# Query weights split in the feed-forward's drain, w1 made ternary during the first attention, second group projected a step earlier

**Trace summary.** The page is one execution under the profiler, slowest core; times in us unless marked ns, Lnnn a source line. Parts: engine busy times, 40 slices in busy tenths (PEclk is TensorE's granted clock), DMA queues, the critical chain, the costliest instruction groups (busy, mean ns, idle before and its releaser), DMA issues.

```text
span 2662.7 us, 43249 instructions
## 1 busy us (share of the span) xinstructions
PE 2260.8 (85%) x14710; PEld 1162.7 (44%) x14919; DVE 1520.0 (57%) x2400; ACT 1035.7 (39%) x1629; POOL 1271.5 (48%) x1076
## 2 busy tenths in 40 slices
PE   8799964666767589999996699999999999999990
PEld 5477742233333245555553344444444444444440
DVE  4599976988889467887788532232323322332226
ACT  2366647898898444555553111111111111111110
POOL 0367643687788522555567640150633703361205
PEclk9799997888888789999998799999999999999995
DMA  6400013345437624445554553353645633554437
GB/s 245 150 1 2 2 65 130 130 180 190 152 131 276 217 53 85 106 106 116 111 134 138 153 132 69 76 150 67 159 113 118 161 75 102 122 148 119 122 68 276
DMA packets 475070, 329.64 MB, mean 124 GB/s; under 512 B 382362, under 2 KB 385434, under 8 KB 474426
## 3 DMA queue, kind: packets, MB, share of 16 engines
q1 hardware_dynamic: 451898, 248.15, 34.7%
q0 software_dynamic: 23040, 79.72, 9.3%
HBM read 101.77 MB, written 136.64 MB: 90 GB/s over the span
## 4 chain that ended last, share of the span: by engine, by line
PE 53%; DVE 6%; issue 3%; POOL 2%; ACT 2%; DMA 1%; SPq 0%; POOLq 0%; ACTq 0%; DVEq 0%
PE e_gate_up L2242 27%; PE e_out L2255 14%; PE a_ring L1018 5%; PE a_out L1064 5%; DVE a_run L1371 1%; DVE weights L1271 1%; PE a_ring L974 1%; DVE a_top L1278 1%; PE a_ring L1052 1%; ACT a_xn L1116 0%; DMA e_mid<-sorted_y,plan_y_rows 0%; DVE a_total L1291 0%; PE a_scores L1035 0%; POOL e_mid_t L2182 0%; ACT weights L1144 0%
## 5 line engine op out<-in xcount | busy, mean ns | idle before, releaser
L2242 PE MATMUL e_gate_up<-weights,keys 128*128 x3337 | 745.0, 380 | 16.7 <-DMA keys<-sorted_x 13.0
L2306 DVE TENSOR_TENSOR e_mid<-e_gate,e_gate_up 128x512 f32<-128x512 f32 x142 | 97.6, 687 | 762.0 <-ACT e_gate L2281 762.0
L2242 PEld LDWEIGHTS e_gate_up<-weights,keys 128*128 128x128 bf16 x3408 | 334.0, 98 | 416.1 <-issue 15.4
L2255 PE MATMUL e_out<-weights,e_mid_t 128*128 x1668 | 377.5, 379 | 5.8 <-issue 1.7
L2281 ACT ACTIVATE e_gate<-e_gate_up 128x512 f32<-128x512 f32 x142 | 84.8, 597 | 640.5 <-PE e_gate_up L2242 640.5
L2255 PEld LDWEIGHTS e_out<-weights,e_mid_t 128*128 128x128 bf16 x1704 | 166.7, 98 | 205.5 <-issue 5.4
L1602 POOL TENSOR_TENSOR f_y<-f_y,f_side 128x512 f32<-128x512 f32 x128 | 186.9, 1460 | 141.2 <-DVE f_y L1885 141.2
L2140 POOL TENSOR_TENSOR e_token<-e_token 1x1 f32<-1x1 f32 x6 | 1.1, 183 | 506.8 <-PE e_out L2255 506.8
L1664 PE MATMUL f_product<-f_xq_t,f_w 128*128 128x512 bf16 x490 | 151.8, 440 | 60.0 <-DVE f_padded L1880 54.2
L2147 POOL TENSOR_TENSOR weights<-raw_weights,weights 128x1024 bf16<-128x1024 f32 x88 | 190.3, 2162 | 7.4
L942 POOL TENSOR_TENSOR a_e<-a_e,a_total 128x616 f32<-128x616 f32 x64 | 76.5, 1216 | 220.1 <-DVE a_total L1293 220.1
(11 more groups left out here) (307 smaller groups left out, 3960.3 us busy)
## 6 DMA issues: line engine op xcount, KB each, us to landing
sorted_x<-f_zero_row SPq DMA_DIRECT2D x8, 8448.0 KB, 24.6
raw_weights<-in_w POOLq DMA_DIRECT2D x88, 512.0 KB, 4.2
sorted_y<-f_zero_row SPq DMA_DIRECT2D x1, 18176.0 KB, 72.1
sorted_y<-e_y_rows SPq DMA_DIRECT2D x71, 256.0 KB, 2.3
x<-in_x SPq DMA_DIRECT2D x4, 2048.0 KB, 20.6
out<-x SPq DMA_DIRECT2D x32, 256.0 KB, 4.6
hidden<-in_w_t SPq DMA_DIRECT2D x1, 4096.0 KB, 17.1
f_second_hidden<-in_w_t SPq DMA_DIRECT2D x1, 4096.0 KB, 13.3
```

Of the source, the lines that this page charges most:

```text
L2242: last = nc.tensor.matmul(gate_up[half][:, part, :], x_t[:, u, a, k, :], plan.weights13[:, bass.ds(expert % 2, 1), b, k, col:col + 512], s ...
L2255: last = nc.tensor.matmul(out[:, :], mid_t[:, u, j // (MC // 2), a, j % (MC // 2), :], plan.weights2[:, bass.ds(expert % 2, 1), b, j, :], ...
L2306: nc.vector.tensor_tensor(mid[:, half, :], gate[:, half, :], gate_up[half][:, 1, :], ALU.mult).then_inc(mid_made, 1)
```

**Starting point.**

| what | value |
|---|---|
| median of 3 runs | 2663.77 us (2662.48 to 2665.22) |
| profiled execution | 2664.55 us, span 2662.7 us |
| PE busy | 2260.8 us, 85% |
| DVE busy | 1520.0 us, 57% |
| ACT busy | 1035.7 us, 39% |
| POOL busy | 1271.5 us, 48% |

**Reference program.**

```python
x = x + attention0(ctx, ctx, layernorm(x), mask)      # 16 heads of 32, masked softmax, output weights and bias
x = x + ffn0(layernorm(x))      # w1 and w2 ternary by their mean |w|; activations rounded to 8 bits;
                                # w1, depthwise convolution of 3 taps, silu, w2
x = x + attention1(layernorm(x), ctx, ctx)            # Wq, bq; 16 heads of 64; softmax; Wo
x = x + moe(layernorm(x))       # router, best 2 of 8 experts, silu(gate) * up, second matrix

def weight_quant(w):
    scale = 1.0 / clip(mean(abs(w)), 1e-05)
    return clip(round(w * scale), -1, 1) / scale
```

**Change tried.** The transposed query weights of the second attention are fetched in the feed-forward's block, into the hidden tile of the even groups once the last even group is used, and split there by ScalarE and GpSimd; GpSimd splits the last two of the four parts at the start of the second attention. The second group's four tiles are turned in step 0 and projected in steps 1 and 2. The sum of |w1| and its ternary form are made in the first attention by ScalarE, in eighths of 128x1024 elements, two pieces in a step: eight sums (steps 3 to 6) and four passes of eight (from step 9). Several tiles now share the memory of the expert weights (`weights13`). Cut:

```diff
 def attention0(...):
+            def w1_sum(k):
+                ...
+                nc.scalar.activation(w1_flat.bitcast(F32)[:, k % 4 * n:(k % 4 + 1) * n], eighth(k), ACT.Abs,
+                                     accum_out=sums[:, k:k + 1]).then_inc(w1_passed, 1)
+            def w1_pass(k):
+                i = k // EIGHTHS
+                part = eighth(k)
+                bias = constants[:, i:i + 1]          # MAGIC, 1 - MAGIC, 2, 1
+                ...
+                if i == 0:
+                    last = nc.scalar.activation(part, part, ACT.Identity, bias=bias, scale=w1_scale[:, 1:2])
+                elif i == 1:
+                    last = nc.scalar.activation(part, part, ACT.Relu, bias=bias)
+                elif i == 2:
+                    last = nc.scalar.activation(part, part, ACT.Relu, bias=bias, scale=-1.0)
+                else:
+                    n = part.shape[1]
+                    last = nc.scalar.activation(w1_flat[:, k % EIGHTHS * n:(k % EIGHTHS + 1) * n], part, ACT.Identity,
+                                                bias=bias, scale=-1.0)
+                last.then_inc(w1_passed, 1)
+            def w1_step(step, i):
+                if 0 <= 2 * (step - SUM_STEP) + i < EIGHTHS:
+                    w1_sum(2 * (step - SUM_STEP) + i)
+                if 0 <= 2 * (step - PASS_STEP) + i < PASSES * EIGHTHS:
+                    w1_pass(2 * (step - PASS_STEP) + i)
...
                 if step + 1 < NT:
                     turned(step + 1)
+                w1_step(step, 0)
                 if step < NT:
                     exponential(step, 1)
...
                     flipped(step - 1, 2)
                     flipped(step - 1, 3)
+                w1_step(step, 1)
 def attention1(...):
         def turns(step):
             b, i = divmod(step, TPS)
+            if b == 0:
+                return range(TPS, 2 * TPS) if i == 0 else ()
             return range(TPS * (b + 1) + 2 * i, TPS * (b + 1) + 2 * i + 2) if i < 2 and b + 1 < B else ()
         def projections(step):
             b, i = divmod(step, TPS)
+            if b == 0:
+                return range(CH // 2 * (i - 1), CH // 2 * i) if 1 <= i <= 2 else ()
             return range(CH // 2 * (i - 2), CH // 2 * (i - 1)) if i >= 2 and b + 1 < B else ()
@@ sync
-            sp.dma_start(raw_q, w["wq_t"].rearrange("(k p) n -> p k n", p=P)).then_inc(wq_in, 16)
@@ gpsimd
+            for k in range(KD // 2, KD):
+                nc.gpsimd.tensor_tensor(wq[:, 1, k, :], raw_q[:, k, :], wq[:, 0, k, :], ALU.subtract
+                                        ).then_inc(w["wq_low"], 1)
@@ scalar
-            act.wait_ge(wq_in, 16)
-            for k in range(KD):
-                nc.scalar.activation(wq[:, 0, k, :], raw_q[:, k, :], ACT.Copy).then_inc(weights_high, 1)
...
+                    norm(("turn", TPS + c // 2))
-            norm(("turn", TPS))
-            norm(("turn", TPS + 1))
@@ vector
-            for k in range(KD):
-                dve.wait_ge(weights_high, k + 1)
-                nc.vector.tensor_tensor(wq[:, 1, k, :], raw_q[:, k, :], wq[:, 0, k, :], ALU.subtract
-                                        ).then_inc(weights_low, 1)
...   # the loop over projected_rest(0, c) and the split of wo now stand behind the small copies of constants
 def ffn(...):
@@ sync
+            sp.wait_ge(hq_used, N - HC)
+            sp.dma_start(raw_q, w["wq_t"].rearrange("(k p) n -> p k n", p=P)).then_inc(w["wq_in"], 16)
@@ gpsimd
+            for k in range(KD // 2):
+                pool.wait_ge(w["wq_high"], k + 1)
+                nc.gpsimd.tensor_tensor(wq[:, 1, k, :], raw_q[:, k, :], wq[:, 0, k, :], ALU.subtract
+                                        ).then_inc(w["wq_low"], 1)
@@ tensor
-            weight_sums(0)
-            pe.wait_ge(weights_made, 1)
@@ scalar
-            sum_half(0, 1, w1_in, w1)
...
+            act.wait_ge(w["wq_in"], 16)
+            for k in range(KD):
+                nc.scalar.activation(wq[:, 0, k, :], raw_q[:, k, :], ACT.Copy).then_inc(w["wq_high"], 1)
@@ vector
-            dve.wait_ge(w1_in, 16)
-            nc.vector.tensor_reduce(sums[:, 0, 0:1], raw[0][:, 0:HC * D // 2], AX.X, ALU.add,
-                                    apply_absolute_value=True).then_inc(first_summed, 1)
-            mean_of(0)
-            for part in range(3):
-                ternary(0, part, w1)
             scales(0)
```

More of the change, by code:

```diff
@@ L130, in norm_on_act, with context @@
     nc.scalar.activation(core.norm_tmp[:, 1, :], core.norm_tmp[:, 0, :], ACT.Sqrt).then_inc(root_ready, 1)
-def context(nc, core, x_in, w, bv_row, keys0, values0, keys1_out, values1_out):
+def context(nc, core, x_in, w, bv_row, wk, wv, keys0, values0, keys1_out, values1_out):
     QUARTERS = 4
@@ L155, in context @@
         wv_bd = sb("wv_bd", [P, P])
-        wk = sb("wk", [P, KD, 2 * D])
-        wv = sb("wv", [P, KD, 2 * D])
         bk = sb("bk", [P, CH[1]])
@@ L337, in attention0 @@
     QUARTER = CH * KEYS
+    EIGHTHS = 8
+    SUM_STEP = 3
+    MEAN_STEP = SUM_STEP + EIGHTHS // 2 + 1
+    PASS_STEP = MEAN_STEP + 1
+    PASSES = 4
+    SMALLEST = 1e-5
     with ExitStack() as stack:
@@ L349, in attention0 @@
         mixed_t = sb("mixed_t", [P, 2, CH, P])
-        wo = sb("wo", [P, CH, D])
-        wo_parts = sb("wo_parts", [P, 2, CH, D], BF16)
+        wo, wo_parts = w["wo"], w["wo_parts"]
         mixed_parts = sb("mixed_parts", [P, 2, 2, CH, P], BF16)
@@ L355, in attention0 @@
         bias = sb("bias", [P, NT, KEYS], BF16)
+        ones = sb("ones", [P, P])
+        constants = sb("constants", [P, PASSES])
+        sums = sb("sums", [P, EIGHTHS + 1])
+        junk = sb("junk", [P, EIGHTHS])
+        w1, w1_scale = w["w1"], w["w1_scale"]
+        w1_raw = w["hidden"][:, :, :].rearrange("p c n -> p (c n)")
+        w1_flat = w1[:, :, :].rearrange("p k n -> p (k n)")
+        w1_mean_bank = lambda: scores[0][:, 0, 511:512]
         scores = [pb(f"scores{h}", [P, 2, 512]) for h in range(2)]
@@ L367, in attention0 @@
         wo_high = sem("wo_high"); wo_low = sem("wo_low"); mixed_high = sem("mixed_high"); mixed_low = sem("mixed_low")
+        constants_made = sem("constants_made"); w1_passed = sem("w1_passed"); w1_summed = sem("w1_summed")
+        w1_mean_made = sem("w1_mean_made"); w1_scale_made = sem("w1_scale_made")
         out_ready = sem("out_ready"); out_added = sem("out_added"); stats_made = sem("stats_made")
@@ L412, in split_mixed @@
                                         ).then_inc(mixed_low, 1)
+            nc.gpsimd.memset(ones[:, :], 1.0).then_inc(constants_made, 1)
+            for i, value in enumerate((MAGIC, 1.0 - MAGIC, 2.0, 1.0)):
+                nc.gpsimd.memset(constants[:, i:i + 1], value).then_inc(constants_made, 1)
             pool.wait_ge(bo_in, 16)
@@ L450, in score_half @@
                     pe.wait_ge(biased, 2 * (t - 1) + half + 1)
+                if t == MEAN_STEP and half == 0:
+                    pe.wait_ge(constants_made, 1 + PASSES)
+                    pe.wait_ge(w1_summed, 1)
+                    nc.tensor.matmul(w1_mean_bank(), ones[:, :], sums[:, EIGHTHS:EIGHTHS + 1], start=True, stop=True)
                 for c in range(CH):
@@ L547, in mixed, with eighth @@
                                      ACT.Copy).then_inc(unit_copied, 1)
+            def eighth(k):
+                n = w1_raw.shape[1] // EIGHTHS
+                return w1_raw[:, k % EIGHTHS * n:(k % EIGHTHS + 1) * n]
+            def w1_sum(k):
+                n = w1_raw.shape[1] // EIGHTHS
+                if k == 0:
+                    act.wait_ge(w["ahead"][2], 16)
+                at_least(act, w1_passed, k - 3)
+                nc.scalar.activation(w1_flat.bitcast(F32)[:, k % 4 * n:(k % 4 + 1) * n], eighth(k), ACT.Abs,
+                                     accum_out=sums[:, k:k + 1]).then_inc(w1_passed, 1)
+                if k == EIGHTHS - 1:
+                    act.wait_ge(w1_passed, EIGHTHS)
+                    nc.scalar.activation(junk[:, :], sums[:, 0:EIGHTHS], ACT.Copy,
+                                         accum_out=sums[:, EIGHTHS:EIGHTHS + 1]).then_inc(w1_summed, 1)
+            def w1_pass(k):
+                i = k // EIGHTHS
+                part = eighth(k)
+                bias = constants[:, i:i + 1]
+                if k == 0:
+                    act.wait_ge(constants_made, 1 + PASSES)
+                    act.wait_ge(w1_scale_made, 1)
+                if i > 0:
+                    act.wait_ge(w1_passed, k + 1)
+                if i == 0:
[14 more added lines that the diff above has]
+                    w1_pass(2 * (step - PASS_STEP) + i)
             norm(0)
@@ L586, in shift @@
                     dve.wait_ge(unit_ready, unit["flip", t - 2, 2 * half + 1] + 1)
+                if t == MEAN_STEP and half == 0:
+                    nc.vector.tensor_scalar(w1_scale[:, 0:1], w1_mean_bank(), 1.0 / (D * 4 * D), SMALLEST,
+                                            ALU.mult, ALU.max).then_inc(w1_mean_made, 1)
```

(113 more changed lines are left out.)

**Estimate beforehand.** The prediction took VectorE to bound the hand-over into the feed-forward, with VectorE and TensorE nearly full in the first attention. Its terms, 16 + 5 + 1 + 8 - 2 = 28 us, gave 2636 us, range 2624 to 2650.

**Outcome.** Change in run time: -0.56%.

The changed kernel took 2649.85 us (median of 5, 2644.79 to 2652.51) against 2663.77 us before: a ratio of 0.9944, 95% interval 0.9931 to 0.9957, so 13.9 us less. The profiled execution took 2649.48 us, its span is 2647.3 us. 28 us had been forecast; half of them came.

A forecast was written before the change was run, and what follows sets the result against it.

The forecast's parts named there:

- Start of the feed-forward: Hand-over into the feed-forward: with w1 already ternary, the norms start near 387.3 us and the chain about 16 us earlier.
- The 40 pieces on ScalarE: First attention: 40 pieces of 128x1024, each about 1 us, placed in ScalarE's waits, lose 2 us in all.
- Another table for Relu: First attention: Relu needing another table pushes ScalarE past VectorE by some 35 us, time near 2671 us; slower 0.05.
- 5 us by the split of the query weights: Second attention: taking 3.89 us of ScalarE and as much of VectorE out brings the first projection forward by 5 us.
- 1 us by the small operations: Second attention: small operations leave the path to the first scores, saving 1 us.
- 8 us by the second group's earlier projection: Second attention: the second group's first half, projected at step 1, fills a stretch where TensorE mostly waits, saving 8 us.

**Why the prediction held in direction and range, and by half in size.**

The prediction said 2636 us, from 28 us saved: 16 at the start of the feed-forward, 5 by the split of the query weights, 1 by small operations moved, 8 by the second group, less 2 in the first attention. Measured were 2649.85 us, 13.9 us saved; the time lay 0.15 us inside its range (2624 to 2650), two of the five executions outside it. As two of the steps failed, that it held at all is partly luck. The main cause of the measured gain is the ternary w1 leaving VectorE at the start of the feed-forward: with that part of the change alone, the first expert product came 12.8 us sooner than before, with the whole change 12.9 us.

- **Start of the feed-forward, 16 us forecast: right.** From the block's first ScalarE instruction to the weight load of the first product it took 32.05 us before and 16.54 us after: 15.51 us.
- **The 40 pieces on ScalarE cost little, 2 us forecast: right in size, but by luck.** The 32 passes took 1.14 to 1.24 us each, the eight sums 1.05 us and 0.20 us more to read the sum out, and near 228 us one fills the 1.16 us in which ScalarE had waited. Near 359 us, behind all of them, VectorE's addition of the output starts 260.50 us after the block's start instead of 260.24, and 260.59 to 260.79 us after it in the four other kernels with the pieces: by themselves they cost 0.3 to 0.6 us. The block took 286.94 us instead of 285.01 and ended 1.76 us later in the trace, and the rest of that came at its end, where eleven matmuls of the output took 4.20 us instead of 2.54 at a granted clock of 0.60 from 369.7 to 374 us. In the run where GpSimd waits at the start of the second attention, with the same pieces, the clock at that place stayed at 1.00 and the block took 285.35 us, so that fall isn't a fixed price of the pieces. But the three other runs with the pieces have it too, and the kernel before does not; whether the pieces bring it on is open.
- **Another table for Relu, the danger named: did not occur.** The pieces stand beside exponentials, and from 104.8 to 386.0 us of the changed kernel's timeline there is no table load.
- **5 us by the split of the query weights: failed.** The step said that taking the split out of ScalarE and VectorE brings the first projection forward by as much. That part came: behind the statistics the way to the first projection became 4.29 us shorter. The step overlooked that the remaining half of the split, put on GpSimd at the block's very start, runs against VectorE's chain of 13 small operations on the layer norm's statistics, and that this chain stands ahead of everything. VectorE's operations of 0.18 us each lasted up to 5.60 us, until GpSimd had ended; the chain went from 5.81 to 10.06 us, and the first projection came 17.64 us after the block's start instead of 17.68. With GpSimd made to wait for the statistics before its split and its clearing, and nothing else changed, the chain took 2.98 us, the first projection came after 10.19 us, and the kernel took 2643.01 us. The Trainium skill, page "SBUF — State Buffer", section "SBUF: two separate sides", calls the port pair of VectorE and GpSimd "an exclusive lock, not a bandwidth split"; by it a VectorE operation with two SBUF inputs is held only by a GpSimd operation that reads SBUF. The traces agree: an addition of two parts of an SBUF tile, begun 0.13 us after GpSimd's split, lasted 2.14 us, and the same addition, begun 0.15 us after the clearing, which reads nothing, took 0.21 us in the kernel before; an operation with one input in PSUM took 0.69 us under the split in the run where GpSimd waits.
- **1 us by the small operations: right.** From the first projection to the first maximum of the scores it took 27.18 us before and 26.06 after.
- **8 us by the second group's earlier projection: failed.** The step took TensorE's idle stretch as free for the work, and idle it was: before the change, for 12.2 of the 23.2 us from the first group's projection to the second's. But the results go through three result banks used in turn, and ScalarE, in program order, first splits the probabilities of step 1, which wait for the DMA transposes of step 0. After 957 us TensorE stood still for 4.75 us and then ran its last twelve matmuls in 5.30 instead of 2.76 us at the lower clock (0.50 granted), so the scores of step 2 began 70.47 us after the block's start instead of 57.40, and the lead won by projecting early was used up when the scores of step 4 began. With the old order of groups put back these began at 92.71 us, against 92.53: the part is worth 0.2 us as it stands. With ScalarE reading the projections out first, they began at 85.47 us, 7.2 us sooner than with the old order of groups and near the 8 us forecast, and the kernel took 2644.88 us. So the room was there; the order of ScalarE's queue kept it shut.

So 15.51 - 1.76 us came at the size forecast, and of the 13 us forecast by the query weights and the second group nearly nothing.

What stays open: the two repairs together weren't tried. Of the 7 us that ScalarE's new order won at step 4, only 3.9 us were left at the first expert product: in the last step TensorE waited 8.00 us instead of 3.46 for VectorE's routing, whose small operations took up to 2.04 us beside GpSimd's work. No run moved GpSimd's work away there.

**What to carry to other kernels.**

Before moving work to an idle engine, look at what the engines it shares ports with do in the same microseconds: GpSimd had little to do at the start of the block, but 4.28 us of work put there cost the critical VectorE chain 4.25 us. Work moved into an idle stretch of TensorE is only worth its time if the engine that empties the result banks gets to them in its program order. And filling an in-order engine is cheap where its own wait is as long as the piece: 40 pieces, of 1.14 us in waits of 1.16 and 1.27 us where the rows were read, cost 0.3 to 0.6 us in all.

**What was not expected of the hardware.**

A clearing of a tile by GpSimd, which reads nothing, also held up VectorE: 128x32 operations with one SBUF input took up to 3.15 us instead of 0.18 in the kernel before, until a clearing of 3.51 us was over, while an addition with two SBUF inputs just ahead of them took 0.21 us. This was there before the change, and it is why letting GpSimd wait brought 7.06 us at the first projection rather than 4.25.

The experts' block, which none of the four runs' edits touches, took between 1168.6 us (changed kernel) and 1179.9 us (with ScalarE reading the projections out first), and 1171.2 us before the change, in the profiled executions, from its first product to the end of the span. With that spread, medians of a few executions didn't separate effects of 5 us here, while positions in the traces did.
